# Local attention over 32 tokens: v as one whole-array product with twelve DMAs a unit, and a new order of the work

**Trace summary.** How to read it: one execution, slowest core, us unless ns; L and a number is a source line. 1 busy time by engine, 2 the same in 40 slices (tenths; PEclk the granted TensorE clock), 3 DMA queues, 4 the chain that set the end, 5 groups by cost and what they waited for, 6 DMA issues and landing times. The chain is left out here.

```text
span 5461.5 us, 198836 instructions
## 1 busy us (share of the span) xinstructions
PE 4916.6 (90%) x79698; PEld 3224.2 (59%) x79698; DVE 3683.0 (67%) x5907; ACT 3530.5 (65%) x7836; POOL 2977.3 (55%) x3701
## 2 busy tenths in 40 slices
PE   3888879998999989998999899998999878798998
PEld 1333357774777557774777567764777534575675
DVE  2777758873887467864888378755877344793883
ACT  3566658873888558873888378864887333673673
POOL 0000058871888368863888188844887000781880
PEclk7899989998999999999999999999999988999998
DMA  2100021110111111111111011110111100110111
GB/s 88 37 26 25 8 67 39 40 38 25 38 39 39 31 31 39 39 31 31 40 39 40 27 34 40 39 39 23 39 39 38 38 1 27 38 35 19 31 35 39
DMA packets 166650, 192.40 MB, mean 35 GB/s; under 512 B 49711, under 2 KB 119244, under 8 KB 164172
## 3 DMA queue, kind: packets, MB, share of 16 engines
q1 hardware_dynamic: 165708, 179.41, 12.2%
HBM read 44.87 MB, written 8.39 MB: 10 GB/s over the span
## 5 line engine op out<-in xcount | busy, mean ns | idle before, releaser
L795 POOL TENSOR_TENSOR arena<-arena 128x1024 f32<-128x1024 f32 x384 | 904.8, 2356 | 17.6 <-DVE arena L729 5.3
L548 PE MATMUL psum<-arena 128*128 128x512 f32 x1536 | 768.5, 624 | 115.5 <-DVE arena L729 55.9
L801 POOL TENSOR_TENSOR arena<-arena,att_rinv 128x1024 f32<-128x1024 f32 x384 | 730.5, 1902 | 56.8 <-POOL arena L795 2.6
L713 ACT ACTIVATE arena<-psum 64x256 f32<-64x256 f32 x1536 | 581.2, 378 | 263.8 <-PE psum L626 248.7
L439 POOL TENSOR_TENSOR arena<-arena,att_scale_qk 128x352 f32<-128x352 f32 x80 | 71.1, 928 | 1228.6 <-PEq L2128 598.9
L737 DVE TENSOR_REDUCE att_ssq<-arena 128x16 f32<-128x1024 f32 x384 | 464.4, 1209 | 138.6 <-ACT arena L659 138.6
L755 DVE TENSOR_REDUCE att_den<-arena 128x8 f32<-128x512 f32 x384 | 263.5, 686 | 432.9 <-ACT arena L690 432.9
L635 PEld LDWEIGHTS psum<-arena 128*128 128x128 f32 x3072 | 410.5, 196 | 190.1 <-issue 175.1
L729 DVE TENSOR_TENSOR arena<-psum,arena 128x512 f32<-128x512 f32 x768 | 490.9, 681 | 0.0
L342 PE MATMUL psum<-hn,ffn_w 128*114 (+3 forms) x972 | 452.5, 617 | 32.4 <-ACT L360 32.4
L548 PEld LDWEIGHTS psum<-arena 128*128 128x128 f32 x1536 | 269.4, 195 | 358.2 <-issue 290.5
(11 more groups left out here) (206 smaller groups left out, 10316.6 us busy)
## 6 DMA issues: line engine op xcount, KB each, us to landing
arena<-arena SPq DMA_DIRECT2D x768, 64.0 KB, 2.0
arena<-arena SPq DMA_DIRECT2D x1536, 32.0 KB, 1.9
arena<-arena SPq DMA_DIRECT2D x128, 128.0 KB, 2.3
arena<-parts SPq DMA_DIRECT2D x384, 32.0 KB
arena<-in_L_wqkv SPq DMA_DIRECT2D x7, 1536.0 KB, 7.2
xres<-xa SPq DMA_DIRECT2D x32, 256.0 KB, 2.3
parts<-arena SPq DMA_DIRECT2D x16, 384.0 KB, 2.9
arena<-in_L_wo SPq DMA_DIRECT2D x7, 512.0 KB, 7.2
```

The source lines that it names most:

```text
L548: mm = nc.tensor.matmul(ps[:, side, :], s.h[:, tile % NT, :], att.wqkv[:, at:at + GW], start=True, stop=True, skip_group_check=True)
L713: ins = nc.scalar.activation(dst, src, ACT.Copy)
L795: nc.gpsimd.tensor_tensor(flat(s.qkr[:, n % 2, :, :]), flat(s.cos[:, :, :]), flat(s.sin[:, :, :]), ALU.add).then_inc(s.s_rotated, 1)
L801: nc.gpsimd.tensor_tensor(qk, qk, s.rinv[:, :].unsqueeze(2).to_broadcast([P, 2 * GH, HD]), ALU.mult).then_inc(s.s_normalised, 1)
```

**Timings so far.**

- median of three runs: 5461.04 us (5456.47 to 5461.21)
- the profiled execution: 5463.28 us, span 5461.5 us
- granted TensorE clock, mean: 0.947
- TensorE busy: 4916.6 us (90%)
- TensorE weight loads busy: 3224.2 us (59%)
- VectorE busy: 3683.0 us (67%)
- ScalarE busy: 3530.5 us (65%)
- GpSimd busy: 2977.3 us (55%)
- DMAs within the arena: 768 of 64 KB, 1536 of 32 KB, 128 of 128 KB

**Task.**

```python
def local_attention(q, k, v):            # q, k: l2-normalised, scaled, rotary applied
    b, h, n, d = q.shape
    w = WINDOW                           # 32
    bq, bk, bv = (t.reshape(b, h, n // w, w, d) for t in (q, k, v))
    def look(t):                         # each block sees the block before it and itself
        p = jnp.pad(t, ((0, 0), (0, 0), (1, 0), (0, 0), (0, 0)))
        return jnp.concatenate([p[:, :, :n // w], p[:, :, 1:]], axis=3)
    bk2, bv2 = (look(bk), look(bv))
    ...
    sim = jnp.einsum('bhwie,bhwje->bhwij', bq, bk2) * QK_SCALE
    sim = jnp.where(mask, -jnp.finfo(sim.dtype).max, sim)
    attn = jax.nn.softmax(sim, -1)
    out = jnp.einsum('bhwij,bhwje->bhwie', attn, bv2)
    return out.reshape(b, h, n, d)

def attn_layer(x, Wqkv, qs, ksc, Wo):
    q, k, v = jnp.split(x @ Wqkv, 3, -1)
    ...
    return out.transpose(0, 2, 1, 3).reshape(b, n, INNER) @ Wo
```

**Change tried.** The v product becomes one whole-array product of 512 columns, whose result (natural order, 128 tokens on 128 partitions) ScalarE copies to a new buffer `vn`. SyncE now brings both arrangements from `vn`: six DMAs fill `vt` and `vs` for each half of the heads, twelve a unit instead of six; `vt` and `vs` have three buffers each. The results of the values go to the lower halves of bank 7 (with the transposed weights) and bank 2 (with v), no longer to the banks of the scores, and the waits change to match. TensorE runs the values directly behind the scores. The steps of all engines have a new order and new offsets, and the reciprocal is a step of its own on VectorE.

```diff
--- before.py
+++ after.py
@@ -453,9 +453,11 @@
         self.m, self.att = m, att
         sb, sem = m.sb, m.sem
         top = att.tables_end
-        self.kt, top = m.carve(top, [P, 3 * 1024])
-        self.vt, top = m.carve(top, [P, self.U, 2, 4, HD])
-        self.vs, top = m.carve(top, [P, 2, 2, 4, HD])
+        self.kt, _ = m.carve(top, [P, 3 * 1024])
+        top += 2 * 1024
+        self.vn, top = m.carve(top, [P, self.U, 2, 4, HD])
+        self.vt, top = m.carve(top, [P, 3, 2, 4, HD])
+        self.vs, top = m.carve(top, [P, 3, 2, 4, HD])
         self.h, at = m.carve(0, [P, self.NT, P])
         self.sq, at = m.carve(at, [P, 2 * GW])
         self.cos, at = m.carve(at, [P, 2, GW])
@@ -497,7 +499,7 @@
         self.s_weights_copied = sem("band_weights_copied")
         self.s_v_projected = sem("band_v_projected")
         self.s_v_copied = sem("band_v_copied")
-        self.s_v_shifted = [sem(f"band_v_shifted{i}") for i in range(2)]
+        self.s_v_shifted = [sem(f"band_v_shifted{i}") for i in range(3)]
         self.s_values_weighted = sem("band_values_weighted")
         self.s_output_copied = sem("band_output_copied")
         self.s_output_projected = sem("band_output_projected")
@@ -508,11 +510,12 @@
         U, G, NT, NB = self.U, self.G, self.NT, self.BLOCKS
         UNITS = SEQS * TILES * G
         H2 = HD // 2
-        SHIFTS = 16 * 6
+        SHIFTS = 16 * 12
         ps = m.psum
         p_qk, p_v, p_qt, p_kt, p_et = ps[:, 0:2, :], ps[:, 2, :], ps[:, 3, :], ps[:, 4, :], ps[:, 7, :]
         p_wo = ps[:, 3, 0:P]
         p_s = ps[:, 5:7, 0:GW // 2].rearrange("p b (c t) -> p b c t", t=HD)
+        p_o = ps[:, 7, 0:GW // 2], ps[:, 2, 0:GW // 2]
 
         def flat(ap):
             return ap.rearrange("p h t -> p (h t)")
@@ -529,7 +532,7 @@
         def shifted(eng, n):
 
             if n >= 0:
-                eng.wait_ge(s.s_v_shifted[n % 2], SHIFTS * (n // 2 + 1))
+                eng.wait_ge(s.s_v_shifted[n % 3], SHIFTS * (n // 3 + 1))
 
         def k_place(tile, g, block):
 
@@ -563,7 +566,6 @@
 
             tile, g = split(n)
             done(pe, s.s_less_maxima, n - 1)
-            done(pe, s.s_output_copied, n - 2)
 
             done(pe, s.s_q_copied, n)
             done(pe, s.s_k_copied, n)
@@ -594,6 +596,7 @@
             done(pe, s.s_weights_divided, n)
 
             done(pe, s.s_weights_copied, n - 1)
+            done(pe, s.s_output_copied, n - 1)
             for c in range(4):
                 mm = nc.tensor.transpose(p_et[:, c * P:(c + 1) * P], s.e[:, n % 2, c, :], m.ident[:, :])
             mm.then_inc(s.s_weights_transposed, 1)
@@ -602,28 +605,24 @@
             tile, g = split(n)
 
             done(pe, s.s_v_copied, n - 1)
-            for b in range(2):
-                for p in range(2):
-                    at = (2 * G + g) * GW + p * GW // 2
-                    mm = nc.tensor.matmul(ps[HD * p:HD * (p + 1), 2, b * GW // 2:(b + 1) * GW // 2], s.h[:, tile % NT, HD * b:HD * (b + 1)],
-                                          att.wqkv[:, at:at + GW // 2], start=True, stop=True, skip_group_check=True)
-            mm.then_inc(s.s_v_projected, 1)
+            done(pe, s.s_output_copied, n - 4)
+            at = (2 * G + g) * GW
+            nc.tensor.matmul(p_v, s.h[:, tile % NT, :], att.wqkv[:, at:at + GW], start=True, stop=True,
+                             skip_group_check=True).then_inc(s.s_v_projected, 1)
 
         def pe_values(pe, n):
-            done(pe, s.s_v_copied, n)
-
             shifted(pe, n)
             done(pe, s.s_weights_copied, n)
 
+            done(pe, s.s_v_copied, min(n + 3, UNITS - 1))
             done(pe, s.s_output_copied, n - 1)
-            done(pe, s.s_less_maxima, min(n + 1, UNITS - 1))
             for c in range(4):
                 for b in range(NB):
                     for p in range(2):
                         rows, out = slice(HD * p, HD * (p + 1)), slice(HD * (b % 2), HD * (b % 2 + 1))
-                        v = s.vt[rows, n % U, b // 2, c, :] if b % 2 else s.vs[rows, n % 2, b // 2, c, :]
-                        at = GW // 2 + HD * c + 32 * (b // 2)
-                        mm = nc.tensor.matmul(ps[out, 5 + p, at:at + 32], v, s.et[rows, c, 32 * b:32 * (b + 1)], start=True, stop=True, skip_group_check=True)
+                        v = (s.vt if b % 2 else s.vs)[rows, n % 3, b // 2, c, :]
+                        at = HD * c + 32 * (b // 2)
+                        mm = nc.tensor.matmul(p_o[p][out, at:at + 32], v, s.et[rows, c, 32 * b:32 * (b + 1)], start=True, stop=True, skip_group_check=True)
             mm.then_inc(s.s_values_weighted, 1)
 
         def pe_project_out(pe, n):
@@ -698,9 +697,8 @@
         def act_v(act, n):
             done(act, s.s_v_projected, n)
 
-            done(act, s.s_values_weighted, n - U)
             shifted(act, n - G)
-            nc.scalar.activation(s.vt[:, n % U, :, :, :].rearrange("p b c d -> p (b c d)"), p_v, ACT.Copy).then_inc(s.s_v_copied, 1)
+            nc.scalar.activation(s.vn[:, n % U, :, :, :].rearrange("p b c d -> p (b c d)"), p_v, ACT.Copy).then_inc(s.s_v_copied, 1)
 
         def act_out(act, n):
             done(act, s.s_values_weighted, n)
@@ -709,7 +707,7 @@
             for p in range(2):
                 for odd in range(2):
                     dst = s.ot[HD * p:HD * (p + 1), :, :].rearrange("p c (i o t) -> p c i o t", i=2, o=2)[:, :, :, odd, :]
-                    src = ps[HD * odd:HD * (odd + 1), 5 + p, GW // 2:GW].rearrange("p (c i t) -> p c i t", c=4, i=2)
+                    src = p_o[p][HD * odd:HD * (odd + 1), :].rearrange("p (c i t) -> p c i t", c=4, i=2)
                     ins = nc.scalar.activation(dst, src, ACT.Copy)
             ins.then_inc(s.s_output_copied, 1)
 
@@ -753,6 +751,8 @@
 
             done(dve, s.s_reciprocals, n - 1)
             nc.vector.reduce_sum(s.den[:, :], flat(s.e[:, n % 2, :, :]).rearrange("p (h t) -> p h t", t=HD), AX_X).then_inc(s.s_weights_summed, 1)
+
+        def dve_reciprocals(dve, n):
             done(dve, s.s_weights_summed, n)
             done(dve, s.s_weights_divided, n - 1)
             nc.vector.reciprocal(s.rden[:, :], s.den[:, :]).then_inc(s.s_reciprocals, 1)
@@ -811,12 +811,15 @@
             k, before = n % U, (n - G) % U
             done(sp, s.s_v_copied, n)
 
-            done(sp, s.s_values_weighted, n - 2)
+            done(sp, s.s_values_weighted, n - 3)
             for p in range(2):
-                first, second = slice(HD * p, HD * p + 32), slice(HD * p + 32, HD * (p + 1))
-                sp.dma_start(s.vs[first, k % 2, :, :, :], s.vt[first, k, :, :, :]).then_inc(s.s_v_shifted[k % 2], 16)
-                sp.dma_start(s.vs[second, k % 2, 1, :, :], s.vt[second, k, 0, :, :]).then_inc(s.s_v_shifted[k % 2], 16)
-                sp.dma_start(s.vs[second, k % 2, 0, :, :], s.vt[second, before, 1, :, :]).then_inc(s.s_v_shifted[k % 2], 16)
+                half, first, second = (slice(HD * p + lo, HD * p + hi) for lo, hi in ((0, HD), (0, 32), (32, HD)))
+                signal = s.s_v_shifted[n % 3]
+                for b in range(2):
+                    sp.dma_start(s.vt[half, n % 3, b, :, :], s.vn[HD * b:HD * (b + 1), k, p, :, :]).then_inc(signal, 16)
+                    sp.dma_start(s.vs[first, n % 3, b, :, :], s.vn[HD * b:HD * b + 32, k, p, :, :]).then_inc(signal, 16)
+                sp.dma_start(s.vs[second, n % 3, 1, :, :], s.vn[32:HD, k, p, :, :]).then_inc(signal, 16)
+                sp.dma_start(s.vs[second, n % 3, 0, :, :], s.vn[P - 32:P, before, p, :, :]).then_inc(signal, 16)
 
         def unit(step, eng, n):
 
@@ -830,51 +833,52 @@
                     sp_work(sp)
                 for n in range(UNITS):
                     sp_shift(sp, n)
-                shifted(sp, UNITS - 2)
-                shifted(sp, UNITS - 1)
+                for n in range(UNITS - 3, UNITS):
+                    shifted(sp, n)
 
             @block.tensor
             def _(pe):
-                for i in range(-1, UNITS + 4):
-                    unit(pe_scores, pe, i - 2)
-                    unit(pe_transpose_weights, pe, i - 3)
-                    unit(pe_qk, pe, i + 1)
-                    unit(pe_project_out, pe, i - 4)
-                    unit(pe_values, pe, i - 3)
-                    unit(pe_v, pe, i)
-                    unit(pe_transpose, pe, i)
+                for i in range(0, UNITS + 5):
+                    unit(pe_scores, pe, i - 3)
+                    unit(pe_values, pe, i - 5)
+                    unit(pe_transpose, pe, i - 2)
+                    unit(pe_qk, pe, i)
+                    unit(pe_project_out, pe, i - 5)
+                    unit(pe_v, pe, i - 1)
+                    unit(pe_transpose_weights, pe, i - 4)
 
             @block.scalar
             def _(act):
                 act.preload_act_table_set("natural_log_exp_and_others")
-                for i in range(-3, UNITS + 2):
-                    unit(act_v, act, i)
-                    unit(act_q, act, i)
```

(34 more changed lines are left out.)

**Predicted.** The prediction took SyncE's twelve DMA issues as the bound, about 8.1 us a unit against TensorE's 7.3: 384 x 0.8 is 307 us longer, giving 5770 us, range 5620 to 5880.

**Effect.** New time over old: 1.0919, so slower.

The changed kernel takes 5958.92 us (5957.51 to 5960.88) against 5458.76 us (5451.37 to 5461.21) for the kernel before, timed together: a ratio of 1.0919, 95% interval 1.09 to 1.0938. That is 500 us more, or 1.30 us for each of the 384 units.

The account below looks back on a forecast made before the run.

Parts of the forecast that it names:

- The bound before: Six windowed layers, kernel before: TensorE is the bound, busy 99.46 us of 100 at clock 1.00, 7.3 us a unit.
- SyncE becomes the bound: SyncE, which issues the value DMAs: twelve a unit do not fit under 7.3 us and set the unit's time.
- The rate of issue: SyncE's twelve issues: about 8.1 us a unit, between 7.6 undisturbed and 8.5 disturbed; 0.8 us longer, 307 us over 384 units.
- TensorE alone would take 7.0 us: TensorE in a windowed unit: v product and fewer array switches save 0.2 to 0.3 us, allowing about 7.0 us.
- The one v product: TensorE's v product as one product in the form of q's and k's: 0.96 us a unit instead of 1.08.
- a kernel with cheap issues: Rival on SyncE: issues cost 0.51 us, twelve take 6.6 us, TensorE stays bound at 7.0, 5350 us; faster given 0.12.

**Why the prediction had the direction right and the size wrong.**

**The bound before, right.** The prediction read that TensorE sets the pace of the windowed attention: busy 99.46 us of 100 at full clock, 7.3 us a unit.

**SyncE becomes the bound, right, and it is the main cause of the measured outcome.** Twelve DMA issues no longer fit under one unit of TensorE. In the changed kernel SyncE issues without pause and a unit takes 8.65 us; ScalarE's copy of v waits for those DMAs to land (428 us over the kernel), and TensorE's value products wait for the copy of the weights that ScalarE makes next (340 us). The kernel before with nothing changed but its six DMAs cut into twelve took 5953 us, 493 us more than before, where the whole change costs 500 us. With nine DMAs it took 5460 us, the same as before. So the count costs nothing until the issues take longer than the unit, and then all of it. The Trainium skill, Perfetto Trace Analysis, section "What 'DMA-bound' means", lists the issuing engine's sequencer as one of three things that can bind, seen as a track that is solid with DMA slices. The trace agrees: slices of 0.54 and 0.59 us and single longer ones, with gaps of 0.04 to 0.10 us, while the 16 DMA engines are busy 26% of the time.

**The rate of issue, the term that was mis-sized.** The prediction took 8.1 us a unit, a point between twelve undisturbed issues (7.6 us) and the rate of a disturbed unit (8.5 us), so 0.8 us longer and 307 us in all. Measured are 8.65 us a unit in the trace and 1.30 us longer by the times. The average was there to be read. In the kernel before, 114 issues between 1420 and 1560 us lasted 0.67 us each, one in nine of them 0.8 us longer than the rest on the mean, with 0.04 us between, so 0.71 us an issue and 8.5 us a unit; after, it is 0.72. With 8.5 us the same sum gives 5922 us. The mistake was to treat long issues as an accident that might stay away. They come at a similar share in both kernels, 30 of 228 issues before and 39 of 376 after between 1420 and 1700 us, so more issues bring more of them. A rate that will be the bound has to be taken as the mean of a long stretch, gaps included; that lies above every undisturbed example. Because of this step the time lies above the upper end of 5880 us, for which 8.4 us had been allowed.

**TensorE alone would take 7.0 us, right for a single unit and wrong as a rate.** With only six of the twelve DMAs, the changed kernel's undisturbed unit is 6.91 us, against 7.3 us before. The one v product brought little of that, 1.02 instead of 1.08 us; the rest came with the new order, and what in it was not tried. Yet that kernel took 5723 us, not the 5350 us that the prediction gave to a kernel with cheap issues; with ten DMAs it took 5754 us. The new order has a cost that the prediction did not name: in or right behind the run of 136 small products TensorE stands still, mostly for 1.2 to 1.9 us, nearly always at points with no wait, 16 us in 200 and 246 us in all with six DMAs. The clock that is granted is lower too, 0.94 from 1260 to 4250 us where the kernel before had 0.97, both of them mixes of the levels of 2.4 and 1.2 GHz, and next to a stop the four wide products of q and k take 2.9 instead of 1.9 us.

A useless wide product of about 1 us between scores and values cost only 109 us where the same product behind the values cost 281 us, so the long run of small products brings the stops about. The stops keep the step of the packets in which TensorE's instructions come: from one to the next lie 123 or 124, 374 or 375, 498 or 499 products, multiples of the 124 to 125 that one packet of TensorE's instructions holds, whatever the place in the unit of 162. That TensorE stands there because the next packet is not yet in is the explanation that fits both; the arrival of a single packet was not seen. The Trainium skill, Runtime: NRT & Kernel Launch, section "Instruction fetch mechanics", says that each sequencer streams its instructions in blocks of 16 KiB by its own DMA queue and that crossing a block is mostly hidden. The trace has an instruction queue that moved 10.26 MB in 626 packets, 16.4 KB each, which agrees with the block. The kernel before crosses these edges without a stop, which agrees with the second point; behind the long run of small products the crossings were not hidden.

**How the two add.** They do not. SyncE allows 8.6 us a unit and TensorE with its stops 7.98, so the slower one sets the time: with twelve issues the second cost hides under the first, and the whole change (5959 us) costs no more than twelve DMAs in the old order (5953 us). This is also why the way to a faster kernel that the prediction named was not open: with the issues well under TensorE's pace this order was still 263 us slower than the kernel before.

**What stays open.** Why about one issue in nine takes 0.8 us longer on the mean was not tried. Nor was it tried how much of the second cost is the stop itself and how much the lower clock behind it, or what a plain move of the values to another place in the order would bring.

**What to carry to other kernels.**

An engine that only issues DMAs has a budget like any other: multiply the DMAs of a step by the mean issue time of a long stretch, gaps and long ones included (0.71 us here), and compare with the period of the step. Below it more DMAs are free, as nine were (6.4 us under 7.3); above it the step takes as long as its issues, 8.6 us for twelve. When small matrix products are moved together, look in the trace for idle time inside the run at places without a wait, and count the instructions from one such stop to the next; an undisturbed unit tells what the order could give, and only the mean over many units tells what it gives.

**What the runs showed of the hardware that was not expected.**

TensorE can stop inside a run of equal products with no wait: 1.26 and 1.69 us behind the 38th and the 51st of 64. The stops lie 124 to 125 products apart or a multiple of that, which is what one packet of instructions holds. With 72 small products, one wide product and then 64 small ones, the stops shrank to 0.8 us at most; with 136 in a row they reached 1.9 us. The cost of a DMA issue on SyncE did not change with its bytes or with its neighbours: 0.59 us for 16, 32 and 64 KB alike, and 0.59 us as well when SyncE issues without pause.
